# GpSimd adds the shared rows in the last chunk of a fused AdaLN, attention and MoE kernel

**Profiler page.** The page is one execution under the profiler, slowest core; times in us unless marked ns, Lnnn a source line. Parts: engine busy times, 40 slices in busy tenths (PEclk is TensorE's granted clock), DMA queues, the critical chain, the costliest instruction groups (busy, mean ns, idle before and its releaser), DMA issues. The chain is left out here.

```text
span 1325.0 us, 17369 instructions
## 1 busy us (share of the span) xinstructions
PE 1232.1 (93%) x6120; PEld 763.5 (58%) x6120; DVE 772.0 (58%) x1376; ACT 546.0 (41%) x925; POOL 532.7 (40%) x341
## 2 busy tenths in 40 slices
PE   4988999999999999999848999979999999995986
PEld 2774555555555555554227888866666565664774
DVE  6527666666666666667856877762222422324897
ACT  2520555555555555556614545432222222221432
POOL 2131466666666666557710353550000000025771
PEclk7995999999999999999977999999999999998998
DMA  7613223333332332223034583539878798827550
GB/s 259 225 47 82 57 66 73 74 73 73 73 73 66 74 73 65 65 66 119 18 103 136 197 265 115 175 128 387 321 298 322 274 378 331 330 111 260 173 172 32
DMA packets 79470, 206.40 MB, mean 156 GB/s; under 512 B 22902, under 2 KB 31734, under 8 KB 74520
## 3 DMA queue, kind: packets, MB, share of 16 engines
q1 hardware_dynamic: 68760, 195.80, 44.8%
q0 software_dynamic: 10624, 9.50, 2.5%
HBM read 163.71 MB, written 41.16 MB: 155 GB/s over the span
## 5 line engine op out<-in xcount | busy, mean ns | idle before, releaser
L767 POOL TENSOR_TENSOR acc<-probs 128x1024 f32<-128x1024 f32 x126 | 301.0, 2409 | 188.5 <-PE ps_o L861 185.4
L976 DVE TENSOR_REDUCE mx<-ps_s 128x1 f32<-128x512 f32 x512 | 317.3, 684 | 88.9 <-PE ps_s L813 87.5
L951 ACT ACTIVATE probs<-ps_t 128x512 f32<-128x512 f32 x512 | 271.1, 599 | 145.9 <-PE ps_t L831 126.2
L813 PE MATMUL ps_s<-stack 96*128 96x512 f32 x512 | 220.3, 453 | 5.6 <-issue 4.0
L831 PE MATMUL ps_t<-stack 98*128 98x512 f32 x512 | 206.5, 414 | 3.1 <-ACT probs L951 3.1
L813 PEld LDWEIGHTS ps_s<-stack 96*128 96x128 f32 x512 | 98.0, 196 | 102.6 <-DVE mx L976 62.4
L831 PEld LDWEIGHTS ps_t<-stack 98*128 98x128 f32 x512 | 96.3, 190 | 69.8 <-ACT probs L951 41.3
L842 PE MATMUL ps_o<-probs,v_all 128*32 128x512 f32 x1024 | 136.4, 605 | 0.0
L1443 POOL MEMSET e_gu<- 128x4096 f32 x1 | 3.5, 3522 | 274.2 <-PE ps_b L1566 274.2
L1726 ACT ACTIVATE gu_h<-gu 128x512 fp32r<-128x512 f32 x44 | 27.8, 632 | 171.9 <-DVE gu L1996 171.9
L1430 POOL DMA_INDIRECT xe_d<-h,slot_i x64 | 73.4, 1147 | 58.9 <-DVE slot_i L1860 41.8
(11 more groups left out here) (240 smaller groups left out, 2053.5 us busy)
## 6 DMA issues: line engine op xcount, KB each, us to landing
e_gu<-in_wgu SPq DMA_DIRECT2D x16, 2816.0 KB, 10.3
ws_raw<-in_wsh SPq DMA_DIRECT2D x44, 768.0 KB
stack<-part SPq DMA_DIRECT2D x184, 128.0 KB, 2.3
e_da<-in_wd_a SPq DMA_DIRECT2D x16, 1024.0 KB, 6.0
e_db<-in_wd_b SPq DMA_DIRECT2D x16, 384.0 KB, 7.5
x_sb<-in_x SPq DMA_DIRECT2D x16, 256.0 KB, 4.2
wm<-in_wmod SPq DMA_DIRECT2D x4, 1024.0 KB, 7.2
xe_d<-zero SPq DMA_DIRECT2D x16, 256.0 KB, 9.0
```

What stands on the lines that cost most here:

```text
L767: eng.tensor_tensor(acc[:, hd, :], old, new, ALU.add).then_inc(s_add[hd], 1)
L813: eng.matmul(bank(what), stack[0:STACK, u % SLOTS3, hd, qt * P:(qt + 1) * P], stack[0:STACK, u % SLOTS3, 2 + hd, cc * HALF:(cc + 1) * HALF ...
L951: eng.activation(probs[:, (QT * u + kt) % RING, hd, cc * HALF:(cc + 1) * HALF], ps_t[tile % BANKS][:], ACT.Exp, scale=SCALE).then_inc(s_ex, 1)
L976: eng.tensor_reduce(mx[:, u % 2, at, cc:cc + 1], bank(("S", u, m)), AX.X, ALU.max)\
```

**Old kernel.**

| what | value |
|---|---|
| median of 3 runs | 1328.24 us (1326.18 to 1328.42) |
| the profiled execution | 1326.75 us, span 1325.0 us |
| busy share of the span: TensorE, VectorE, ScalarE, GpSimd | 93%, 58%, 41%, 40% |
| window 1224 to 1314 us: busy TensorE, VectorE, GpSimd | 81.04, 79.82, 56.21 us of 90 |
| granted TensorE clock in that window | 0.94 of full speed |

**Task.**

```python
shared = silu(x @ Wsg) * (x @ Wsu) @ Wsd
shared = shared * jax.nn.sigmoid(x @ Wse)
...
ye = jnp.einsum('ecf,efh->ech', g * u, Wd)          # rows of the experts
y_pair = ye[sel, posc] * (w * valid)[:, None]       # 4 rows for each token, weighted
out = shared.at[tok].add(y_pair)
...
x = x + gb * ffn(h)
```

**Patch.** The addition of `rest` for tiles 0 to 11 goes from VectorE to GpSimd. GpSimd's program has it in the gather loop: before the gathers of tile t it waits for the summed and gated tile t - 3 and for its `rest`, and adds. VectorE keeps the addition for tiles 12 to 15, which now waits for the earlier totals.

```diff
+    BEHIND = 3
...
+            def add_rest(t):
+                eng.wait_ge(s_sum, 4 * t + 4)
+                eng.wait_ge(s_rest[t % 2], 16 * (t // 2 + 1))
+                eng.tensor_tensor(total[t % 2], total[t % 2], rest[t % 2], ALU.add).then_inc(s_tot, 1)
+
             for t in range(TT):
+                if 0 <= t - BEHIND < REST:
+                    add_rest(t - BEHIND)
                 ge(eng, s_tot, t - GOT + 1)
                 for k in range(TOPK):
                     eng.indirect_dma_start(
...
-                eng.wait_ge(s_sum, 4 * t + 4)
-                if t < REST:
-                    eng.wait_ge(s_rest[g], 16 * (t // 2 + 1))
-                    eng.tensor_tensor(total[g], total[g], rest[g], ALU.add).then_inc(s_tot, 1)
-                else:
+                if t >= REST:
+                    eng.wait_ge(s_sum, 4 * t + 4)
+                    eng.wait_ge(s_tot, t)
                     eng.wait_ge(s_xc, 16 * QC * CH)
                     eng.tensor_tensor(res[:, q], total[g], res[:, q], ALU.add).then_inc(s_tot, 1)
```

**After the run.** The edit cost 0.96% of the run time.

The change makes the kernel slower: 1340.07 us (1339.26 to 1341.85) against 1327.72 us of the kernel before on the same chips, a ratio of 1.0096 with a 95% interval from 1.0079 to 1.0114. The profiled span grows from 1325.0 to 1337.5 us.

The account below looks back on a forecast made before the run. GpSimd was to bound the last chunk: from 1223 us, 76 us of gathers and 18 us of additions to 1317 us, then 2, 5 and 6 us to near 1330 instead of 1322.4; plus 6 to 7 us, 1334 us, range 1325 to 1342.

Parts of the forecast that it names:

- Direction and mechanism: Last chunk: early gain and 8 us off VectorE lost waiting for GpSimd; plus 6 to 7 us, slower by over 0.2% 0.66.
- the early start of the chunk: Last chunk: without VectorE's idle 11.87 us for rows from DRAM, its early stages start up to 12 us sooner.
- The first addition stands near 1223 us: GpSimd, last chunk: first addition can't start before about 1223 us, same wait as before; tile 3's gathers stand behind it.
- GpSimd's work for a tile: GpSimd from 1223 us: 13 tiles of four 1.46 us gathers, 76 us, plus 18 us of additions; ends near 1317 us.
- the way to the other side: Last chunk: gathers 1.30 us apart, rest rows 3 us sooner; GpSimd ends by 1306 us, time about 1323 us.
- What stands behind GpSimd's last work: After 1317 us: tile 15 lands 2 us, weighting and adding 5 us, gated additions 6 us; end near 1330 us.
- Its premise: VectorE, last chunk: twelve additions of 0.69 us, about 8 us, leave it for GpSimd.

**Why the kernel became slower, and where the prediction was right and wrong.**

The change was forecast to cost 6 to 7 us; it cost 12.35 us (1340.07 against 1327.72). The main cause: in the last chunk GpSimd now sets the pace. For each token tile it has four indirect gathers and the addition in one program, and needs 7.77 us from one addition to the next, where VectorE made a total every 6.0 us before. Over eleven steps that is 19.4 us. Against it stand 1.7 us by which the first addition starts sooner than the first addition before, and 5.2 us behind the twelfth: the span ends 30.8 us after its start instead of 36.0 us; by then VectorE has summed the next tile already. That leaves the 12.5 us by which the span grew. With three gathers in place of four the step was 6.11 us and the kernel took 1320.73 us instead of 1340.07; with an addition of 16 columns, all waits kept, the step was 6.85 us and the time 1328.52 us. The chain of work that ended last runs through GpSimd's twelfth addition in the changed kernel, in the one with 16 columns and in one with the addition four tiles behind, and in these three the span ended 30.1 to 30.8 us after that addition's start.

**Direction and mechanism: right.** The prediction said that the work taken off VectorE, twelve additions of about 8 us, and the early start of the chunk would be lost in waiting for GpSimd. VectorE's wait of 11.87 us for the rows read back from DRAM did vanish, and TensorE ran on through it. But VectorE then stood still for 8.01 us at tile 2, whose buffer comes free only after GpSimd's addition for tile 0, and eight times in all, for 19.8 us, it waited for a first row that ScalarE could make only when such a buffer's store had landed.

**The first addition stands near 1223 us: right, to 1.7 us.** It started at 1221.30 us, after 10.04 us of waiting for the rows read back from DRAM. That the gathers of tile 3 stood behind it cost nothing that shows: with the addition four tiles behind, and tile 3's gathers ahead of the wait, the kernel took 1343.49 us, not less. There the first gather of each tile waited 0.77 us for the addition right ahead of it, and the step was 7.96 us.

**GpSimd's work for a tile: this is the term that was mis-sized.** The sum took four gathers at the 1161 ns of the kernel before with a gap of 0.30 us, and 1.5 us for an addition and its gap: 7.34 us for a tile. It measured 7.77 us, which is 4.7 us more over the eleven steps. From the first addition to the last gather GpSimd took 1320.55 - 1221.30 = 99.25 us instead of the 94 us of the sum. The additions were busy for 16.1 us of it, about what was forecast, so that it was the gathers that were priced too low: their mean was 1294 ns. The prediction even named shorter gathers, undisturbed by VectorE, as the way to the other side; they became longer. The timeline of the changed kernel shows one reason:

```profile
1249.65 1.75 DVE L1872 TENSOR_TENSOR ws_l<-ws_raw,ws_h 128x1536 fp32r<-128x1536 f32 x1
...
1250.12 2.15 POOL L1459 DMA_INDIRECT e_gu<-ye_d,slots  x1 [0.30 <-issue]
```

A gather of 1.00 us at its shortest took 2.15 to 2.49 us in seven places between 1237 and 1315 us, each beside VectorE's split of the weights (the instruction of 128 x 1536 above, the low part of the shared expert's weights). The first gather behind an addition took 1.28 or 1.29 us where it met no split, but for the very first, with 1.01 us. Not every meeting counts: in the kernel before, four gathers that had begun about 0.2 us ahead of a split took 1.14 or 1.15 us, and four that began behind a split's start took 1.77 to 2.15 us. That the meeting causes the longer gather is read from the trace; no run separated it.

**What stands behind GpSimd's last work: wrong.** The prediction let the last gather, tile 15's weighting and adding, and 6 us of gated additions follow each other and put VectorE's end near 1330 us. VectorE ended at 1334.96 us. The last gather wasn't on that path: it was issued by 1320.55 us, and ScalarE came to tile 15 only at 1322.87 us. The path left GpSimd at the twelfth addition, at 1306.72 us: the store of tile 11 (2.03 us), the first row of tile 13 that waits for its buffer, then the split and the whole last stage of the shared expert, 28.2 us to VectorE's end, where the forecast's own steps leave 26.3 us (1330 less 1223 and eleven steps of 7.34). The 5.0 us by which the end near 1330 us was missed are these: 1.7 us less for the first addition, 4.7 us more for the eleven steps, 2.0 us more for what stands behind the twelfth. The forecast of the time was short by more than that, since by its own sum VectorE's end moves by 7.6 us, from 1322.4 to 1330, and it gave 6 to 7 us, and 1334 us for 1328.24, without a reason for the difference; the end moved by 12.5 us. In the last stage twelve gate matmuls took 4.61 us where the twelve up matmuls behind them took 2.75. The windows of these two stretches in the changed kernel (busy us of TensorE, weight loads, VectorE, ScalarE, GpSimd, then granted clock, share of the DMA engines and GB/s):

```profile
1314.10:1318.80 4.70, 4.63 (x13) 3.69 (x14) 4.59 (x8) 1.35 (x2) 3.79 (x4) 0.64 0.03 2
1318.80:1321.60 2.80, 2.80 (x14) 2.27 (x14) 2.22 (x4) 0.60 (x1) 1.44 (x2) 1.00 0.04 3
```

TensorE had stood idle for 2.54 us before, waiting for the split, and came back at a mean granted clock of 0.64, which works out as some 0.7 of the stretch at 1.2 GHz and the rest at 2.4 GHz.

**What the prediction left out: the addition costs VectorE more on GpSimd than it did on VectorE.** Its premise was that about 8 us leave VectorE. Twelve additions of 0.69 us did leave, 8.3 us, but VectorE's busy time rose from 772.0 to 774.6 us, so its other instructions took 10.9 us more. In the timeline of the changed kernel:

```profile
1243.79 2.06 DVE L1891 TENSOR_TENSOR part<-part,gbt 128x512 f32<-128x512 f32 x1
1243.98 1.31 POOL L1452 TENSOR_TENSOR part<-part,e_gu 128x512 f32<-128x512 f32 x1
```

The multiplication takes 0.69 us elsewhere; beside GpSimd's addition of 1.31 us it took 2.06, the sum of the two within 0.06 us. The Trainium skill, page SBUF — State Buffer, section Who interferes with whom, states that a VectorE instruction with two SBUF inputs and a GpSimd instruction that reads SBUF exclude each other, the later one waiting for the whole of the other. The trace agrees that they exclude each other: with the addition cut to 16 columns VectorE's busy time fell to 764.2 us, 7.8 us below that of the kernel before, which is nearly all of the 8.3 us. That the later one waits does not show in the recorded starts: the multiplication began 0.19 us ahead of the addition and was the one that took longer. In the changed kernel this wasn't what set the time, since VectorE was waiting anyway and three gathers for each tile in place of four brought 19.3 us with every addition in place. But with twelve spare additions on GpSimd and none taken off VectorE, the kernel before rose to 1337.72 us: there VectorE set the pace, and GpSimd waited for it. As relief for VectorE the move had nothing to give; what it did give was the early start of the chunk, and that was lost to GpSimd's pace.

**What to carry to other kernels.**

Before an operation is moved to an engine that looks idle, count that engine's work in the stretch for one unit (here a tile), gaps included, and compare it with the pace there: GpSimd was busy for 40% of the span, but where it mattered its gathers filled 6.1 us for a tile (73.2 us for twelve), and VectorE made a total every 6.0 us. Take what the move costs the engine that it is meant to relieve into the sum: with both operands in SBUF, twelve additions of 1.29 us on GpSimd lengthened VectorE's work by 11.4 us, more than the 8.3 us that the move takes off it. Then follow the last moved piece to the end through the buffers that it sets free and the transfers that are issued behind it, and not only through the data.

**What the runs showed of the hardware.**

An elementwise addition of 128 x 512 float32 took 692 ns on VectorE and 1291 ns on GpSimd (the mean of the twelve spare additions), a ratio of 1.87. In the changed kernel GpSimd's mean was 1345 ns, because one of the twelve, beside VectorE's split, took 1.91 us; the others took 1.27 to 1.31 us. The Trainium skill, page GPSIMD Engine Reference, section 3.1 on elementwise work, gives 1.96 for a larger addition, and the trace comes near it.

Not expected was that the hold shows on both engines: VectorE's 0.69 us became 2.06 beside an addition of 1.31 us, almost exactly the two lengths together, and GpSimd's addition of 16 columns, 0.21 us by itself, took 1.60 us and ended 0.07 us after VectorE's split. Issuing an indirect gather, too, took 2.15 to 2.49 us in seven places beside that split and 1.00 us at its shortest.
